# Earlier finishing of the spilled quarters, reordered loads and sums, and one evacuation less in a two-level Strassen matmul chain

## Chip, cores and metric

One Trainium2 chip, the kernel on one of its cores. The metric is the device time of one execution in microseconds. Before: 2193.71 us, the median of 3 runs (2193.57 to 2196.32).

## The reference

```python
f = relu(einsum('bld,ldf->bf', x, W_enc) + b_enc)      # x [2048,2,1024], W_enc [2,1024,4096]
x_hat = einsum('bf,lfd->bld', f, W_dec) + b_dec        # W_dec [2,4096,1024]
```

All of it is fp32. Both einsums are plain matrix products: 2048 x 2048 by 2048 x 4096, then 2048 x 4096 by 4096 x 2048.

## The kernel before, in words

**Two levels of Strassen-Winograd.** The work is four passes (`enc` 0 and 1, `dec` 0 and 1), each a square product of 2048. A pass is cut into quadrants and computed by seven outer products of 1024, in the order O1, O7, O2, O6, O4, O5, O3; there are 28 outer products, u = 0 to 27. An outer product is again cut into quarters and computed by seven inner products of 512, positions 0 to 6, so there are 196 products, q = 7u + position. An inner product is 48 matmuls of 512 columns on PE, in two halves (c = 0, 1) of 24: four tiles n, two contraction slices k, and three terms for fp32 accuracy (a_hi w_hi, a_lo w_hi, a_hi w_lo, L793 to L795).

**Operands.** Each outer product has four quarters of A ("11", "12", "21", "22") and four of W in SBUF slots (`a_raw`, `w_raw`, six slots of 1 MiB each). An outer operand such as S2 or T4 is a chain: SP loads a first term (L403), ScalarE negates it where the recipe says so (L598), and GpSimd adds a second term by an accumulating DMA (`add_term`, L469). Operands used again later are kept in DRAM (`keep`, L476). "Chained" operands have such a second term (S3, S2, S1, S4 of `enc` 0 and of `dec`, and T3, T2, T4, T1); "unchained" ones are plain loads. Inside an outer product the DVE makes the inner sums S3, S2, S1, S4 (L660, L665, L670, L672) and T3, T2, T4, T1 (L681, L686, L691, L693) in place.

**Steps.** Every engine walks the same list of steps, written out by hand; step q prepares product q while PE still works on earlier ones. In step q ScalarE makes `a_hi` (L553) and `w_hi` (L556) of each half, evacuates product q - 1 where it starts a fresh quarter (L576), runs `finish` jobs (L587: bias and Relu on a quarter, four calls of 512 columns) and negations. Each half's buffers are a ring of three. The DVE makes `a_lo` (L633) and `w_lo` (L641), the inner sums, and adds the other evacuations onto a quarter of the output (L718). All engines are in order, and so are the DMA queues of SP and GpSimd.

**Outputs.** Output quarters lie in `quarter0` (MAIN) and `quarter1` (OTHER). In the encoder passes the result of O7 (called P7 here) is written to DRAM (`spilled`) and added later, by an accumulating DMA of GpSimd (`add_spilled`, L484), onto two outputs: C21, finished after O4 (u = 4 and 11), and C22, which lies complete in MAIN after O6 and O7 and is finished during O3 (u = 6 and 13). Each of them is four quarters. `SPILLED_AT` says in which step GpSimd issues the add; `OUTPUT_AT` says in which step ScalarE runs `finish`, and SP stores the quarter to `f_raw` (L412) one step later. The next pass writes MAIN afresh from u = 7 and 14 on, so its evacuations wait for those stores (`wait_stored`).

**Loads.** SP issues the loads of outer product u + 1 during u: A11, W11 and W12 at position 0, the others at positions 3 and 4. SP waits for semaphores only ahead of the loads at positions 0, 3 and 4, for slots that are kept, and for stores. `NEG_AT` says when ScalarE negates which quarter: 2 x position means the end of that position's step, 2 x position - 1 means between its two halves.

**Start and tail.** The first product has four small pieces. In step 1 the DVE makes S3, S2, T3, T2 in this order. After the last product the DVE evacuates it onto a quarter (L718, two calls), then joins the loaded output with MAIN (L740) and adds the same banks again to that (L747, four calls), each of which releases a store.

Of the kernel before, what the change touches and what calls it, by code (L numbers as in the profile page):

```python
# [25 lines left out]
O1, O7, O2, O6, O4, O5, O3 = range(7)  # L26
# [9 lines left out]
POSITIONS = 7  # L36
# [57 lines left out]
def adds_spilled(u):  # L94

    (kind, _), o = what(u)
    return {O4: OTHER, O3: MAIN}.get(o) if kind == "enc" else None


def recipe(u, side):  # L100
    (kind, half), o = what(u)
    name = OUTER[o][side]
    if kind == "enc" and half == 1 and name[0] == "S":
        return name, (name, False, [])
    return name, RECIPES[name]
# [29 lines left out]
def counts():  # L135

    first, terms_before, terms, kept, kept_before = {}, {}, {}, {}, {}
    for side, slots in ((0, A_SLOTS), (1, W_SLOTS)):
        loads, adds, keeps = [0] * slots, [0] * slots, [0] * slots
        for u in range(OUTERS):  # L140
# [13 lines left out]
FIRST, TERMS_BEFORE, TERMS, KEPT, KEPT_BEFORE = counts()  # L154


NEG_AT = {(0, "11"): (-1, 2), (1, "11"): (-1, 3), (1, "12"): (-1, 4), (0, "21"): (-1, 6),
          (0, "12"): (-1, 8), (1, "22"): (-1, 9), (0, "22"): (-1, 10), (1, "21"): (-1, 11)}
NEG_ORDER = sorted(((u + NEG_AT[side, b][0]) * 2 * POSITIONS + NEG_AT[side, b][1], list(NEG_AT).index((side, b)), u, side, b)
                   for u in range(OUTERS) for side, b in NEG_AT if recipe(u, side)[1][1])  # L160
# [55 lines left out]
def output_steps():  # L216

    at = {}
    for u in range(OUTERS):
        (kind, half), o = what(u)  # L220
        for how, b, c in outputs_of(u):
            for s in SUBS:
                if (u, s) == LAST_BLOCK:
                    continue
                evac = u * POSITIONS + LAST_PART[s] + 1
                if adds_spilled(u) == b:
                    step = (evac if o == O4 else u * POSITIONS + SUB_OF.index(s) + 1) + 5
                else:
                    step = evac if o == O7 else evac + 1
                at.setdefault(step, []).append((u, how, b, c, s))  # L230
    return at
# [7 lines left out]
for u_ in range(OUTERS):  # L239
    for s_ in SUBS:  # L240
        if adds_spilled(u_) is not None:
            at_ = u_ * POSITIONS + (LAST_PART[s_] if adds_spilled(u_) == OTHER else SUB_OF.index(s_)) + 2
            SPILLED_AT.setdefault(at_, []).append((u_, s_))
STEPS = PRODUCTS + 12

# [1 line left out]
def build(nc, xT, w_enc, b_enc, w_dec, b_dec, out):  # L247
# [9 lines left out]
    with ExitStack() as ctx:  # L257
# [46 lines left out]
        def slot(side, u, b):  # L304
            return raw[side][:, SLOT[side][u][b], :]
# [7 lines left out]
        def chunks(u, pos):  # L313

            return 2 * (u * POSITIONS + pos + 1)
# [4 lines left out]
        def wait_loaded(eng, side, u, b):  # L320
            i = SLOT[side][u][b]
            eng.wait_ge(loaded[side][i], FIRST[side, u, b])
            if recipe(u, side)[1][2]:
                eng.wait_ge(term_added[side][i], TERMS[side, u, b])
# [9 lines left out]
        def wait_kept(eng, side, u, b):  # L334
            if is_kept(u, side):
                eng.wait_ge(kept[side][SLOT[side][u][b]], KEPT[side, u, b])
# [56 lines left out]
        @block.sync  # L393
        def _(sp):
            def load(u, side, b):
                if u >= OUTERS:
                    return
                name, (term, _, _) = recipe(u, side)
                s = SLOT[side][u][b]
                wait_source(sp, u, side, term, b)  # L400
                if KEPT_BEFORE[side, u, b]:
                    sp.wait_ge(kept[side][s], KEPT_BEFORE[side, u, b])
                sp.dma_start(raw[side][:, s, :], source(u, side, term, b)).then_inc(loaded[side][s], 16)  # L403

            def store(u, how, b, c, s):
                if how == FINISH:
                    sp.wait_ge(finished, FINISHED[u, b, s])
                else:
                    wait_complete(sp, u, b, s)
                i, j = AT[s]  # L410
                to = spilled[u // len(OUTER), i, j, :, :] if how == SPILL else result(u, c, s)
                sp.dma_start(to, part(b, s)).then_inc(stored[b][s], 16)  # L412

            for k in range(KT):
                cols = slice(k * N, (k + 1) * N)
                sp.dma_start(a_raw[:, 0, cols], xT[0, 0, 0, 0, :, cols]).then_inc(piece_loaded[0][k] if k < KT - 1 else loaded[0][0], 16)
            for side, b in ((0, "12"), (1, "21"), (0, "21"), (1, "12"), (1, "22"), (0, "22")):
                load(0, side, b)
            for step in range(STEPS):
                u, pos = divmod(step, POSITIONS)  # L420
                v = u + 1
                if pos == 0:
                    if u >= 1 and v < OUTERS:
                        sp.wait_ge(a_split, chunks(u - 1, 6))
                        sp.wait_ge(w_split, chunks(u - 1, 6))
                    load(v, 0, "11")
                    load(v, 1, "11")
                    load(v, 1, "12")
                if pos == 3 and v < OUTERS:
                    sp.wait_ge(a_summed, SUMS_EACH * u + S4)  # L430
                    sp.wait_ge(a_split, chunks(u, 2))
                    load(v, 0, "21")
                    sp.wait_ge(a_split, chunks(u, 3))
                    load(v, 0, "12")
                    sp.wait_ge(w_split, chunks(u, 3))
                    load(v, 1, "22")
                if pos == 4 and v < OUTERS:
                    sp.wait_ge(a_split, chunks(u, 4))
                    load(v, 0, "22")
                    sp.wait_ge(w_split, chunks(u, 4))  # L440
                    load(v, 1, "21")
                for job in OUTPUT_AT.get(step - 1, []):
                    if job[1] in (FINISH, STORE, SPILL):
                        store(*job)
                if step == PRODUCTS - 5:
                    sp.wait_ge(a_split, chunks(OUTERS - 2, 6))
                    wait_stored(sp, UNDER[OUTERS - 1, "12", LAST_BLOCK[1]][0], LAST_BLOCK[1], UNDER[OUTERS - 1, "12", LAST_BLOCK[1]][1])
                    sp.dma_start(tail()[0], tail()[1]).then_inc(tail_loaded, 16)
            store_tail(sp, 0)
            for i in range(2):  # L450
                sp.wait_ge(tail_stored[i], 16 * NT // 2)
            for b in range(2):
                for s in SUBS:
                    wait_stored(sp, b, s, STORED[OUTERS - 1, b, s])
# [171 lines left out]
        def _(dve):  # L626
# [16 lines left out]
            def make_lo_first(c):  # L643
                for h in range(KT // 2):
                    k = c * (KT // 2) + h
                    at, cols = slice(h * N, (h + 1) * N), slice(k * N, (k + 1) * N)
                    for side, hi, lo, made, split in ((0, a_hi, a_lo, a_hi_made, a_split), (1, w_hi, w_lo, w_hi_made, w_split)):
                        dve.wait_ge(made if h else piece_hi[side], c + 1)
                        dve.tensor_tensor(lo[:, c, at], raw[side][:, 0, cols], hi[:, c, at].bitcast(f32), ALU.subtract).then_inc(split if h else piece_lo[side], 1)

            def sum_a(u, pos):
                a11, a12, a21, a22 = (slot(0, u, b) for b in A_BLOCKS)
                g = raw[0][:, A_SLOT[u]["G"], :]
                made = SUMS_EACH * u
                if pos == (0 if u > 0 else 1):
                    wait_loaded(dve, 0, u, "21")
                    if u > 0:
                        wait_kept(dve, 0, u - 1, "22")
                        dve.wait_ge(a_split, chunks(u - 1, 5))
                    dve.tensor_tensor(g, a11, a21, ALU.subtract).then_inc(a_summed, 1)  # L660
                if pos == 1:
                    wait_loaded(dve, 0, u, "22")
                    wait_kept(dve, 0, u, "21")
                    dve.wait_ge(a_summed, made + S3)
                    dve.tensor_tensor(a21, a22, g, ALU.subtract).then_inc(a_summed, 1)  # L665
                if pos == 2:
                    wait_kept(dve, 0, u, "11")
                    dve.wait_ge(a_summed, made + S2)
                    dve.wait_ge(a_split, chunks(u, 1))
                    dve.tensor_tensor(a11, a21, a11, ALU.add).then_inc(a_summed, 1)  # L670
                    wait_kept(dve, 0, u, "12")
                    dve.tensor_tensor(a12, a12, a21, ALU.subtract).then_inc(a_summed, 1)  # L672
# [48 lines left out]
            for step in range(PRODUCTS + 1):  # L721
                if step < PRODUCTS:
                    u, pos = divmod(step, POSITIONS)
                    if step == 0:
                        make_lo_first(0)
                        make_lo_first(1)
                    else:
                        make_lo_a(step, 0)
                        make_lo_w(step, 0)
                        make_lo_a(step, 1)  # L730
                    if step == 1:
                        make_lo_w(step, 1)
                    sum_a(u, pos)
                    if step > 1:
                        make_lo_w(step, 1)
                    sum_w(u, pos)
                if step > 0 and not BY_ACT[step - 1]:
                    evacuate(step - 1)
            dve.wait_ge(tail_loaded, 16)
            dve.tensor_tensor(tail()[0], tail()[0], part(MAIN, LAST_BLOCK[1]), ALU.add).then_inc(tail_joined, 1)  # L740
# [85 lines left out]
```

## Time and profile before

| what | value |
|---|---|
| median of 3 runs | 2193.71 us |
| the profiled execution | 2194.2 us |
| its span, first to last instruction | 2192.4 us, granted clock 0.992 |
| PE busy | 2150.4 us, 98% |
| DVE, ScalarE busy | 1779.8 us, 1111.3 us |
| DMA | 531.07 MB, mean 242 GB/s |

An engine's busy time is the sum over its instructions. With PE busy for 98% the only time to be had is what PE idles, what it works at the lower clock, and what lies before its first and after its last product.

### The profile page before, as it was taken

The numbers are of one execution on the slowest core, as the hardware profiler recorded it, in microseconds if no ns is written. First come the engines' busy times: TensorE is split into PE (matmuls) and PEld (weight loads), VectorE is DVE, ScalarE is ACT, GpSimd is POOL, SyncE is SP. The second block draws the span as 40 slices with busy tenths as digits, with TensorE's granted clock in tenths as the row PEclk, the third lists the DMA queues.
The fourth block names the chain that finished last, engine by engine and source line by source line (L and its number), as shares of the span: only waits on it lengthen the run. The fifth ranks groups of instructions, "written<-read, shape, count | busy, mean of one in ns | idle before, by whom it ended". The sixth has DMA issues, their size and how long they took to land.

```text
span 2192.4 us, 23248 instructions
## 1 busy us (share of the span) xinstructions
PE 2150.4 (98%) x9428; PEld 1775.7 (81%) x9428; DVE 1779.8 (81%) x1346; ACT 1111.3 (51%) x1113; POOL 174.5 (8%) x227
## 2 busy tenths in 40 slices
PE   8999999999999999999998999999999999899998
PEld 6888888888878888888877888888888888788886
DVE  7679888988777888898866788889887878788986
ACT  4645644555554454554556455456536444344442
POOL 0101101100000000100011010011001011101000
PEclk9999999999999999999999999999999999999999
DMA  9958987997766775864789699699758899979953
GB/s 302 330 216 255 344 241 218 298 311 226 261 200 218 226 241 160 203 204 152 257 251 314 263 289 340 201 231 251 194 207 248 282 247 298 296 203 253 250 134 72
DMA packets 74410, 531.07 MB, mean 242 GB/s; under 512 B 8512, under 2 KB 8512, under 8 KB 10048
## 3 DMA queue, kind: packets, MB, share of 16 engines
q0 software_dynamic: 32112, 233.85, 45.5%
q1 hardware_dynamic: 41040, 294.14, 34.3%
q10 hardware_dynamic: 1152, 1.60, 0.2%
q8 instruction: 75, 1.23, 0.2%
q14 instruction: 31, 0.25, 0.0%
HBM read 370.17 MB, written 159.38 MB: 242 GB/s over the span
## 4 chain that ended last, share of the span: by engine, by line
PE 91%; DMA 4%; DVE 2%; ACT 2%; issue 1%; SPq 0%; POOL 0%; DVEq 0%; POOLq 0%; ACTq 0%
PE ps L793 30%; PE ps L795 30%; PE ps L794 30%; DMA f_raw<-quarter 2%; DMA f_sum<-a_raw 1%; DMA a_raw<-xT 1%; ACT quarter L587 1%; DVE w_lo L641 0%; ACT a_hi L553 0%; ACT a_raw L598 0%; SPq L403 0%; ACT w_raw L598 0%; DVE a_lo L633 0%; DVE a_raw L670 0%; DVE quarter L718 0%
## 5 line engine op out<-in xcount | busy, mean ns | idle before, releaser
L793 PE MATMUL ps<-a_hi,w_hi 128*128 128x512 f32 x3120 | 1218.5, 391 | 31.4 <-DVE w_lo L641 17.6
L794 PE MATMUL ps<-a_lo,w_hi 128*128 128x512 f32 x3120 | 1216.9, 390 | 0.0
L795 PE MATMUL ps<-a_hi,w_lo 128*128 128x512 f32 x3120 | 1216.8, 390 | 0.0
L553 ACT ACTIVATE a_hi<-a_raw 128x1024 fp32r<-128x1024 f32 x390 | 412.8, 1058 | 757.8 <-PE ps L795 743.4
L633 DVE TENSOR_TENSOR a_lo<-a_raw,a_hi 128x1024 fp32r<-128x1024 f32 x390 | 476.6, 1222 | 317.8 <-ACT a_hi L553 317.8
L793 PEld LDWEIGHTS ps<-a_hi,w_hi 128*128 128x128 f32 x3120 | 587.7, 188 | 158.1 <-issue 36.3
L795 PEld LDWEIGHTS ps<-a_hi,w_lo 128*128 128x128 f32 x3120 | 587.6, 188 | 122.5
L794 PEld LDWEIGHTS ps<-a_lo,w_hi 128*128 128x128 f32 x3120 | 587.8, 188 | 122.0
L641 DVE TENSOR_TENSOR w_lo<-w_raw,w_hi 128x1024 fp32r<-128x1024 f32 x390 | 476.3, 1221 | 22.4 <-ACT w_hi L556 22.4
L556 ACT ACTIVATE w_hi<-w_raw 128x1024 fp32r<-128x1024 f32 x390 | 408.2, 1047 | 137.3 <-DVE w_raw L693 54.6
L718 DVE TENSOR_TENSOR quarter<-ps,quarter 128x1024 f32<-128x1024 f32 x328 | 389.9, 1220 | 45.9 <-PE ps L795 45.9
L576 ACT ACTIVATE quarter<-ps 128x1024 f32<-128x1024 f32 x64 | 65.0, 1025 | 82.2 <-PE ps L795 58.2
L598 ACT ACTIVATE w_raw<-w_raw 128x2048 f32<-128x2048 f32 x48 | 91.5, 1906 | 25.0 <-DMA w_raw<-w_dec 12.4
L598 ACT ACTIVATE a_raw<-a_raw 128x2048 f32<-128x2048 f32 x36 | 68.8, 1910 | 48.1 <-DMA a_raw<-xT 14.6
L587 ACT ACTIVATE quarter<-quarter,b_enc_cols 128x512 f32<-128x512 f32 x128 | 81.2, 709 | 0.0
L665 DVE TENSOR_TENSOR a_raw<-a_raw 128x2048 f32<-128x2048 f32 x28 | 64.1, 2290 | 10.0 <-DMA f_sum<-a_raw 4.0
L681 DVE TENSOR_TENSOR w_raw<-w_raw 128x2048 f32<-128x2048 f32 x28 | 64.0, 2286 | 4.0 <-DMA w_raw<-w_dec 4.0
L469 POOL DMA_DIRECT2D a_raw<-f_raw x32 | 27.8, 870 | 487.5 <-ACT a_raw L598 425.8
L693 DVE TENSOR_TENSOR w_raw<-w_raw 128x2048 f32<-128x2048 f32 x28 | 64.2, 2292 | 1.0
L691 DVE TENSOR_TENSOR w_raw<-w_raw 128x2048 f32<-128x2048 f32 x28 | 64.2, 2293 | 0.0
L672 DVE TENSOR_TENSOR a_raw<-a_raw 128x2048 f32<-128x2048 f32 x28 | 64.1, 2290 | 0.0
L670 DVE TENSOR_TENSOR a_raw<-a_raw 128x2048 f32<-128x2048 f32 x28 | 64.1, 2289 | 0.0
(31 smaller groups left out, 367.0 us busy)
## 6 DMA issues: line engine op xcount, KB each, us to landing
w_raw<-w_dec SPq DMA_DIRECT2D x40, 1024.0 KB, 12.6
w_raw<-w_enc SPq DMA_DIRECT2D x39, 1024.0 KB, 14.8
w_raw<-w_enc POOLq DMA_DIRECT2D x32, 1024.0 KB, 11.3
w_sum<-w_raw POOLq DMA_DIRECT2D x32, 1024.0 KB, 16.6
w_raw<-w_sum SPq DMA_DIRECT2D x32, 1024.0 KB, 11.3
f_raw<-quarter SPq DMA_DIRECT2D x32, 1024.0 KB, 12.6
a_raw<-f_raw SPq DMA_DIRECT2D x32, 1024.0 KB, 9.4
a_raw<-f_raw POOLq DMA_DIRECT2D x32, 1024.0 KB, 13.2
```

The lines of the kernel that those rows point to most:

```text
L553: act.activation(a_hi[:, r, :], slot(0, u, A_OF[pos])[:, cols], ACT.Copy).then_inc(a_hi_made, 1)
L556: act.activation(w_hi[:, r, :], slot(1, u, W_OF[pos])[:, cols], ACT.Copy).then_inc(w_hi_made, 1)
L576: act.activation(part(to, s)[:, cols], ps[q % 2 * PAIRS + n][:, :], ACT.Copy).then_inc(act_evacs, 1)
L587: act.activation(tile, tile, ACT.Relu, bias=b_enc_cols[:, at:at + 1]).then_inc(finished, 1)
L598: act.activation(slot(side, u, b), slot(side, u, b), ACT.Copy, scale=-1.0).then_inc(negated, 1)
L633: dve.tensor_tensor(a_lo[:, r, :], slot(0, u, A_OF[pos])[:, cols], a_hi[:, r, :].bitcast(f32), ALU.subtract).then_inc(a_split, 1)
L641: dve.tensor_tensor(w_lo[:, r, :], slot(1, u, W_OF[pos])[:, cols], w_hi[:, r, :].bitcast(f32), ALU.subtract).then_inc(w_split, 1)
L691: dve.tensor_tensor(b21, b21, b11, ALU.subtract).then_inc(w_summed, 1)
L718: dve.tensor_tensor(part(to, s)[:, cols], ps[q % 2 * PAIRS + n][:, :], part(before, s)[:, cols], ALU.add).then_inc(dve_evacs, 1)
L793: pe.matmul(bank, w_hi[:, r, w], a_hi[:, r, x], start=start, stop=False, skip_group_check=True)
L794: pe.matmul(bank, w_hi[:, r, w], a_lo[:, r, x], start=False, stop=False, skip_group_check=True)
L795: last = pe.matmul(bank, w_lo[:, r, w], a_hi[:, r, x], start=False, stop=stop, skip_group_check=True)
```

## The change

```diff
-NEG_AT = {(0, "11"): (-1, 2), (1, "11"): (-1, 3), (1, "12"): (-1, 4), (0, "21"): (-1, 6),
+NEG_AT = {(0, "11"): (-1, 2), (1, "11"): (-1, 3), (1, "12"): (-1, 4), (0, "21"): (-1, 7),
...
                 if adds_spilled(u) == b:
-                    step = (evac if o == O4 else u * POSITIONS + SUB_OF.index(s) + 1) + 5
+                    step = (evac if o == O4 else u * POSITIONS + SUB_OF.index(s) + 1) + 3
...
-            at_ = u_ * POSITIONS + (LAST_PART[s_] if adds_spilled(u_) == OTHER else SUB_OF.index(s_)) + 2
+            at_ = u_ * POSITIONS + (LAST_PART[s_] if adds_spilled(u_) == OTHER else SUB_OF.index(s_)) + 1
...
+            def load_first(u, chained):
+                for side, b in ((0, "11"), (1, "11"), (1, "12")):
+                    if u < OUTERS and bool(recipe(u, side)[1][2]) == chained:
+                        load(u, side, b)
...
-                    load(v, 0, "11")
-                    load(v, 1, "11")
-                    load(v, 1, "12")
+                    load_first(v, True)
+                if pos == 2:
+                    load_first(v, False)
...
+            def s3(u):
...
+            def s2(u):
...
                     if step == 1:
                         make_lo_w(step, 1)
-                    sum_a(u, pos)
-                    if step > 1:
-                        make_lo_w(step, 1)
-                    sum_w(u, pos)
-                if step > 0 and not BY_ACT[step - 1]:
+                        s3(u)
+                        sum_w(u, pos)
+                        s2(u)
+                    else:
+                        sum_a(u, pos)
+                        if step > 0:
+                            make_lo_w(step, 1)
+                        sum_w(u, pos)
+                if 0 < step < PRODUCTS and not BY_ACT[step - 1]:
                     evacuate(step - 1)
```

`s3` and `s2` hold the two sums and the waits that stood in `sum_a`. So: ScalarE negates quarter A21 of the next outer product half a step later; GpSimd issues the adds of P7 one step earlier in its own list; ScalarE finishes the eight quarters of each encoder pass that get P7 two steps earlier, and SP stores them two steps earlier; unchained first loads stand at position 2 of SP's list; in step 1 the order is S3, T3, T2, S2; and the last product is no longer evacuated onto a quarter.

## Rows read from the trace of the kernel before

**Rows 1.** The page: busy time (share) and count; DMA queues with packets, MB, share.

```profile
PE 2150.4 (98%) x9428; PEld 1775.7 (81%) x9428; DVE 1779.8 (81%) x1346; ACT 1111.3 (51%) x1113; POOL 174.5 (8%) x227
...
q0 software_dynamic: 32112, 233.85, 45.5%
q1 hardware_dynamic: 41040, 294.14, 34.3%
```

**Rows 2.** PE's waits near 36, 579, 611, 1122, 1158, 1887 us: total, times, longest.

```profile
PE ps L793 <- issue: 5.6, 1, 5.6
...
PE ps L793 <- DVE w_lo L641: 1.2, 1, 1.2
...
PE ps L793 <- DVE w_lo L641: 4.6, 1, 4.6
...
PE ps L793 <- DVE w_lo L641: 2.4, 1, 2.4
...
PE ps L793 <- DVE w_lo L641: 7.9, 1, 7.9
...
PE ps L793 <- issue: 7.8, 1, 7.8
```

**Rows 3.** Windows: length, busy (count) of PE, PEld, DVE, ACT, POOL; PEclk, DMA share, GB/s.

```profile
1158.00:1161.50 3.50, 3.50 (x9) 2.73 (x10) 2.33 (x3) 3.50 (x6) 0.86 (x1) 0.50 1.06 248
...
1111.30:1202.00 90.70, 79.45 (x338) 64.03 (x337) 58.60 (x44) 54.16 (x54) 12.21 (x17) 0.96 1.02 313
```

**Rows 4.** Timeline of DVE and ACT in step 1: start, length, instruction [idle before, releaser].

```profile
27.14 2.29 DVE L665 TENSOR_TENSOR a_raw<-a_raw 128x2048 f32<-128x2048 f32 x1 [3.16 <-DMA a_raw<-xT]
...
29.61 1.92 ACT L598 ACTIVATE a_raw<-a_raw 128x2048 f32<-128x2048 f32 x1 [7.65 <-DMA a_raw<-xT]
```

**Rows 5.** The chain that ended last, 560 to 613 us; then ACT's timeline there.

```profile
562.79 4.55 ACT quarter L587 x8
...
586.45 19.54 DMA f_raw<-quarter
...
606.01 1.94 ACT L576 ACTIVATE quarter<-ps 128x1024 f32<-128x1024 f32 x2 [12.46 <-DMA f_raw<-quarter]
```

**Rows 6.** The chain that ended last, 1102 to 1200 us.

```profile
1103.84 4.56 ACT quarter L587 x8
...
1110.65 0.94 ACT a_hi L553
...
1120.96 1.14 DVE w_lo L641
...
1129.31 21.43 DMA f_raw<-quarter
...
1168.94 25.82 DMA f_sum<-a_raw
```

**Rows 7.** GpSimd's timeline: the add of P7's last quarter in u = 14.

```profile
1115.18 1.22 POOL L484 DMA_DIRECT2D quarter<-spilled  x1
```

**Rows 8.** Timelines of GpSimd and ACT, u = 4 to 5; landing of that P7 add.

```profile
387.98 1.24 POOL L484 DMA_DIRECT2D quarter<-spilled  x1
...
DMA to landing us min/median/max: 30.0/30.0/30.0
...
406.01 1.90 ACT L598 ACTIVATE a_raw<-a_raw 128x2048 f32<-128x2048 f32 x1
409.54 1.07 ACT L553 ACTIVATE a_hi<-a_raw 128x1024 fp32r<-128x1024 f32 x1 [1.62 <-PE ps L795]
```

**Rows 9.** Timelines of SP and ACT in u = 24.

```profile
1855.94 9.35 SPq L403 DMA_DIRECT2D w_raw<-w_sum  x2
...
1884.52 1.06 ACT L556 ACTIVATE w_hi<-w_raw 128x1024 fp32r<-128x1024 f32 x1 [15.13 <-DMA w_raw<-w_dec]
```

**Rows 10.** DVE's timeline at the end.

```profile
2183.37 1.23 DVE L718 TENSOR_TENSOR quarter<-ps,quarter 128x1024 f32<-128x1024 f32 x1 [1.40 <-PE ps L795]
...
2186.83 2.48 DVE L747 TENSOR_TENSOR a_raw<-ps,a_raw 128x512 f32<-128x512 f32 x4
```

More of the change, by code:

```diff
@@ L649, in make_lo_first @@
                         dve.tensor_tensor(lo[:, c, at], raw[side][:, 0, cols], hi[:, c, at].bitcast(f32), ALU.subtract).then_inc(split if h else piece_lo[side], 1)
+            def s3(u):
+                a11, a21, g = slot(0, u, "11"), slot(0, u, "21"), raw[0][:, A_SLOT[u]["G"], :]
+                wait_loaded(dve, 0, u, "21")
+                if u > 0:
+                    wait_kept(dve, 0, u - 1, "22")
+                    dve.wait_ge(a_split, chunks(u - 1, 5))
+                dve.tensor_tensor(g, a11, a21, ALU.subtract).then_inc(a_summed, 1)
+            def s2(u):
+                a22, a21, g = slot(0, u, "22"), slot(0, u, "21"), raw[0][:, A_SLOT[u]["G"], :]
+                wait_loaded(dve, 0, u, "22")
+                wait_kept(dve, 0, u, "21")
+                dve.wait_ge(a_summed, SUMS_EACH * u + S3)
+                dve.tensor_tensor(a21, a22, g, ALU.subtract).then_inc(a_summed, 1)
             def sum_a(u, pos):
-                a11, a12, a21, a22 = (slot(0, u, b) for b in A_BLOCKS)
-                g = raw[0][:, A_SLOT[u]["G"], :]
+                a11, a12, a21 = (slot(0, u, b) for b in ("11", "12", "21"))
                 made = SUMS_EACH * u
[L655 to L660, printed above, removed]
+                if pos == 0 and u > 0:
+                    s3(u)
                 if pos == 1:
[L662 to L665, printed above, removed]
+                    s2(u)
                 if pos == 2:
@@ L732, in _ @@
                         make_lo_w(step, 1)
-                    sum_a(u, pos)
-                    if step > 1:
-                        make_lo_w(step, 1)
-                    sum_w(u, pos)
-                if step > 0 and not BY_ACT[step - 1]:
+                        s3(u)
+                        sum_w(u, pos)
+                        s2(u)
+                    else:
[4 more added lines that the diff above has]
+                if 0 < step < PRODUCTS and not BY_ACT[step - 1]:
                     evacuate(step - 1)
```

## The prediction, made blind

> **What bounds the kernel now.** The page first: PE is busy for 2150.4 us of 2192.4 [rows 1], so 42 us can be had at most, and an edit on another engine counts only where PE waits for it. PE's 9428 matmuls make 0.228 us each, so a product of 48 takes 10.9 us and one of its halves 5.45. PE's own waits come next [rows 2]; there are few. The large ones I call A (5.6 us, outer product u = 0), B (1.2, u = 7), C (4.6, u = 7), D (2.4, u = 14), E (7.9, u = 14) and G (7.8, u = 24); a small one in u = 15, about 1 us, is F. After E PE ran at the lower of its two levels: 9 matmuls in 3.5 us [rows 3] where 15.4 fit, 1.5 us lost. I count the same 1.5 for C, whose stall is shorter. Third, the chain of waits says what ended each. C: ScalarE sat idle 12.46 us for the store of a quarter, which SP issued at 586.45 and which took 19.54 us [rows 5]; E is the same in u = 14, with 21.43 us [rows 6]. B and D begin with eight `finish` calls in a row, 4.55 and 4.56 us on ScalarE [rows 5, 6], after which `a_hi`, `a_lo`, two sums and `w_lo` follow without a pause until PE gets its half. A is the DVE's row of sums in step 1 [rows 4]. G is a wait for the last accumulating DMA of outer product 24 (idle 15.13 us on ScalarE) [rows 9]. After PE's last matmul 9.0 us are left [rows 10].
>
> **P7 onto C22, finish two steps sooner: C, E, B, D.** The eight calls in step 50 are C22's "21" and C12's "12" together; the new steps put C22's four at 46, 48, 49 and 52, so step 50 has four calls and step 51 none (u = 14 alike: 95, 97, 98, 101). Four calls are 2.3 us. *B* (1.2) is shorter than that and goes; next there is PE itself. *D*: the negation of A11 (1.9) stands behind the calls, so the chain there is the later one; the 2.3 us come off it, and I take D down by 2.3, with a trace of it left. Step 49 now has eight calls in B's place: 2.3 us more on ScalarE, but the DVE has two evacuations and a 2.29 us sum there and is later than `a_hi`; I price it at nothing, and at 2.3 in the bad case, twice.
>
> *C and E*: the store was late because `finish` ran in step 51 and SP then stood at step 52, whose loads wait for products of u = 7; only behind them came the store. In step 49 the calls begin one product, 10.9 us, ahead of step 50's (562.79), and eight of them are done by 557. No load stands ahead of the store any more. Even at the 21.43 us of the longest store [rows 6] it lands at 578, and ScalarE wants it at 593.5 (606.01 less 12.46) [rows 5]. In u = 14 the same count gives 1119 against some 1139. Both stalls go whole: C 4.6 + 1.5 = 6.1, E 7.9 + 1.5 = 9.4. The last quarter of C22 is stored at step 53 instead of 55 and wanted at 56; it was in time before.
>
> P7's add needs no earlier place for three quarters of four: GpSimd already stood waiting for the evacuation. The fourth was queued behind the add for A11 of u = 15, whose negation ended at 1110.6 [rows 6], and went out at 1115.18 [rows 7]; now it stands a step ahead of that add and goes out before the crowded stretch.
>
> **The same edit in u = 4: a new wait, H.** C21 of the first pass has its adds in a stretch where GpSimd's queue is full. The add for quarter "22" was issued at 387.98 and landed 30.0 us later, at 418.0 [rows 8]. Its new place is one `keep` earlier in that queue. A 1 MiB transfer takes 998 us / 223 = 4.5 us of all 16 DMA engines in the software queue (45.5% of 2192.4 us, 233.85 MB) and 2.7 us in the hardware one [rows 1]; one `keep` less is 2.7 to 4.5 us, so it lands at 413.5 to 415.3, and I take 415. `finish` of this quarter now stands in step 36, where ScalarE arrives at 406.0 [rows 8]. It waits 9 us, finishes (2.3) and negates A11 (1.9, formerly at 406.01), so `a_hi` of product 37 starts at 419.2 instead of 409.54. From such an `a_hi` to the end of the second half's `w_lo` it is 1122.1 - 1110.6 = 11.5 us in D [rows 6], 9.7 without the negation within: 428.9. The row at 409.54 starts when PE begins product 36 (its ring buffer comes free then), so PE wants that half 1.5 products, 16.3 us, later, at 425.8. *H costs 3.1 us; I take 3.5*, since `w_hi` and the kept A12 come later too. Below: nothing, if the add lands by 411. Above: 6, if it gains nothing in the queue. Quarters "21" and "12" then wait less, for their places have room. In u = 11 the adds met an emptier queue and I count nothing.
>
> **F: the crowded stretch.** From 1111 to 1202 us the DMA engines are full, share 1.02 [rows 3]: 24 transfers for u = 15 (loads, adds, keeps), stores, P7's last quarter. With D and E gone PE comes 11.7 us sooner to product 106, whose operands were already about 1 us late (F). What leaves the stretch is P7's add and one store, 4.5 + 2.7 = 7.2 us, and it starts four calls (2.3) sooner: 2.2 us stay as a wait. A `keep` that took 25.82 us [rows 6] is next on that chain, and moves with it. The adds are dearer than the mean of their queue, which has cheap keeps in it. So I take 1.3 us of new loss; bounds 1 gained and 6 lost. The Trainium skill ("DMA: Bandwidth & Descriptors", section "Queues, rings and completion order") says that a DMA engine serves in turn the queues for which it has work. By that the store that leaves SP's queue gives GpSimd's nothing while SP's is still occupied; the sum would be 2.7 us higher. The rows of one stretch full from end to end don't tell the two apart.
>
> **A: sums in step 1.** The DVE idled 3.16 us for A22, then made S2, T3, T2 [rows 4]. W's loads were issued ahead of A22's, so T3 now fills the idle time, with T2 behind it and S2 from about 29.2. S2 ends at 31.5 instead of 29.4, which `a_hi` doesn't feel: ScalarE negates until 31.53 [rows 4]. `a_lo` starts at 32.6 instead of 33.9 (27.14 and three sums of 2.25). The DVE then works back to back until the second half. Gain 1.3; bounds 0 (the full DMA queues of u = 0 take it back in u = 1) and 3.0 (the slow clock ends sooner).
>
> **Tail.** Now: last matmul 2183.35, then an evacuation, the join, four sums to 2189.31 [rows 10]. Changed: the join lies under the last product, the fourth sum starts at 2183.4 and takes 0.62 to 0.69. Gain 5.2; the store behind it, 3.1 us, is as before. Bounds 4.5 and 5.5.
>
> **Loads at position 2.** SP waits for nothing between positions 0 and 2 unless a store stands there. In u = 24 none does: the unchained A11 was issued first, now it goes behind two W loads that kept SP until 1865.3 [rows 9], still ahead of the landing at 1884.5 that G waits for. Total work ahead of that landing is the same. G: nothing; bounds 2.7 gained (a hardware transfer leaves) and 2 lost. **A21's negation** half a step later lets `a_hi` of position 4 start 1.9 us sooner and holds GpSimd's add, with those queued behind it, 1 to 4 us; in the full stretches the queue has work meanwhile. Nothing; up to 2 lost.
>
> **Sum.** Gains A 1.3, B 1.2, C 6.1, D 2.3, E 9.4, tail 5.2: 25.5. Losses H 3.5, F 1.3: 4.8. Net 20.7 us. Span 2192.4 - 20.7 = 2171.7; the execution has 1.8 us around it (2194.2), so 2173.5; the median of the runs lies 0.5 below that execution: 2173.0 us.
>
> **Rivals.**
> *1. The queues take it back.* In u = 15, and in u = 1, the landing stays where it was but for the 7.2 us, and keeps in the queue add to it: F 6 instead of 1.3, A 0, H 6: 2173 + 4.7 + 1.3 + 2.5 = 2181. For it: share 1.02 over 91 us. Against: fewer transfers in it.
> *2. Nothing new is late.* H and F fall away and A11's move eases G by 2.7: 2173 - 3.5 - 1.3 - 2.7 = 2165.5. Against: the 30 us landing.
> *3. The change doesn't do what it says*: the stores go out sooner but SP, in order, still holds C22's third quarter behind a load. C and E stay: 2173 + 15.5 = 2188.5. Against: step 50 has no load.
> *4. Slower.* ScalarE waits for P7's add in u = 4, with everything behind it. H grows one for one with the landing beyond 412; all gains are used up from a landing at 412 + 24 = 436, that is 48 us after issue. For 60 us H is 36 less the 3.5: about 2197. Against: the 30.0 us seen there [rows 8], with one transfer more ahead.
>
> **Numbers.** Forecast 0.55 (own range 2167 to 2178), rival 1 0.20, rival 2 0.13, rival 3 0.05, rival 4 0.05, no change 0.02. Range 2164 to 2182. A change of less than 0.2% (4.4 us) can't be told from none: faster 0.91, same 0.04, slower 0.05.
>
> **What would show it.** Right: no wait of ScalarE's evacuation (L576) for `f_raw<-quarter`; PE's waits near 579, 611 and 1158 us gone; the last L747 within 1 us of the last matmul; a wait of ScalarE's L587 for `quarter<-spilled` near 405, with a PE wait of 2 to 4 us near 418; G as before. Wrong: C or E still there, H above 6, or PE waits at the start of other outer products.

## The result and the profile after

2183.47 us, the median of 6 runs (2182.54 to 2184.18), against 2193.90 for the kernel before (6 runs beside it). Ratio 0.9949, 95% interval 0.9936 to 0.9962. In a second comparison, with new runs of both, 2181.80 against 2194.17, ratio 0.9939 (0.9927 to 0.9952). So the change gains 10 to 12 us where 20.7 were forecast, and the time lies above my range (2164 to 2182) in the first comparison and 0.2 us inside it in the second. The profiled execution of the first has a span of 2180.7 us; that of before had 2192.4.

The page of the changed kernel, for [rows 1] (busy us, share and count; then from the groups: count, busy us, mean ns, idle before and its releaser):

```profile
PE 2151.3 (99%) x9428; PEld 1776.1 (81%) x9428; DVE 1778.2 (82%) x1344; ACT 1111.6 (51%) x1113; POOL 174.6 (8%) x227
...
L593 ACT ACTIVATE quarter<-quarter,b_enc_cols 128x512 f32<-128x512 f32 x128 | 81.2, 709 | 9.0 <-DMA quarter<-spilled 9.0
L670 DVE TENSOR_TENSOR a_raw<-a_raw 128x2048 f32<-128x2048 f32 x28 | 64.0, 2286 | 8.9 <-DMA x_sum<-a_raw 4.5
```

PE's waits of the changed kernel (us in total, times, longest), for [rows 2]. The first two are of the whole run; then, in order, the stretches 25 to 45 us (A), 255 to 280 (u = 3), 412 to 436 (u = 5, H), 1105 to 1130 (D), 1175 to 1200 (u = 15, F) and 1338 to 1360 (u = 17):

```profile
PE ps L810 <- issue: 21.0, 6, 7.8
PE ps L810 <- DVE w_lo L647: 3.3, 5, 1.0
...
PE ps L810 <- issue: 4.3, 1, 4.3
...
PE ps L810 <- DVE w_lo L647: 1.0, 1, 1.0
PE ps L810 <- issue: 1.0, 1, 1.0
...
PE ps L810 <- issue: 4.0, 1, 4.0
...
PE ps L810 <- DVE w_lo L647: 0.6, 1, 0.6
...
PE ps L810 <- issue: 3.0, 1, 3.0
...
PE ps L810 <- DVE w_lo L647: 1.4, 2, 1.0
PE ps L810 <- issue: 1.0, 1, 1.0
```

The stretches near 579, 611 and 1158 us have no row any more: B, C and E are gone. New are rows at 1.0 us in u = 3 and u = 17, and H and F are larger than priced.

Waits alone don't add up to the time, since PE also loses after a wait. So I count differently from here on: in PE's timeline I take the starts of the half products (24 matmuls, 5.44 us in a steady stretch), and a stretch has lost the time between two of these starts less 5.44 us for each half between them. In us:

| kernel | A | u=1 | u=3 | H, u=5 | B | C | D | E | F, u=15 | u=17 | G, u=24 |
|---|---|---|---|---|---|---|---|---|---|---|---|
| before | 8.9 | 0.0 | 0.0 | 0.0 | 1.5 | 6.5 | 3.5 | 10.0 | 1.2 | 0.0 | 10.4 |
| changed | 7.3 | 1.0 | 2.8 | 5.6 | 0.0 | 0.0 | 0.9 | 0.0 | 4.9 | 3.2 | 10.8 |
| changed, second | 7.5 | 0.2 | 2.4 | 5.0 | 0.0 | 0.0 | 0.9 | 0.0 | 4.3 | 2.7 | 10.3 |

D and E are divided at the start of product 102 here. The sum falls from 42.0 to 36.5; 0.7 us more come from an earlier start of product 1 (18.96 us instead of 19.65; in the other profiles of the changed kernel and its variants, whose code is the same up to there, from 18.83 to 20.05, so it is the luck of one execution), and 5.6 from the tail: the last matmul ends 9.1 us ahead of the span's end before and 3.5 after. Together 11.8 us, and the spans differ by 11.7.

### The profile page after: what moved, and what is told of

Its sections match the earlier page's. It is cut to its first block, busy times and chain, and to the rows that moved or that the text cites. A ratio compares the mean times of both kernels' runs of the same rounds, so it can differ in the third digit from the quotient of the medians.

```text
span 2180.7 us, 23245 instructions
## 1 busy us (share of the span) xinstructions
PE 2151.3 (99%) x9428; PEld 1776.1 (81%) x9428; DVE 1778.2 (82%) x1344; ACT 1111.6 (51%) x1113; POOL 174.6 (8%) x227
## 4 chain that ended last, share of the span: by engine, by line
PE 84%; DMA 6%; DVE 6%; issue 3%; ACT 1%; SPq 0%; POOL 0%; DVEq 0%; POOLq 0%; ACTq 0%
PE ps L810 28%; PE ps L812 28%; PE ps L811 28%; DMA f_sum<-a_raw 1%; DMA quarter<-spilled 1%; DVE w_lo L647 1%; DMA x_sum<-a_raw 1%; DVE quarter L731 1%; DVE a_lo L639 1%; DMA w_raw<-w_enc 1%; DMA a_raw<-x_sum 1%; DVE a_raw L685 1%; DMA a_raw<-xT 1%; DMA a_raw<-f_sum 1%; DVE a_raw L683 1%
## 5 line engine op out<-in xcount | busy, mean ns | idle before, releaser
L670 DVE TENSOR_TENSOR a_raw<-a_raw 128x2048 f32<-128x2048 f32 x28 | 64.0, 2286 | 8.9 <-DMA x_sum<-a_raw 4.5
L694 DVE TENSOR_TENSOR w_raw<-w_raw 128x2048 f32<-128x2048 f32 x28 | 64.0, 2285 | 2.5 <-DMA w_raw<-w_dec 1.8
L706 DVE TENSOR_TENSOR w_raw<-w_raw 128x2048 f32<-128x2048 f32 x28 | 64.2, 2292 | 1.0
L699 DVE TENSOR_TENSOR w_raw<-w_raw 128x2048 f32<-128x2048 f32 x28 | 64.0, 2285 | 0.0
L704 DVE TENSOR_TENSOR w_raw<-w_raw 128x2048 f32<-128x2048 f32 x28 | 64.0, 2284 | 0.0
## 6 DMA issues: line engine op xcount, KB each, us to landing
a_raw<-f_raw POOLq DMA_DIRECT2D x32, 1024.0 KB, 13.5
```

## Experiments

Each kernel is the changed one with the edit shown, but for one that starts from the kernel before; each was timed beside the kernel before, whose median was 2195.19, 2194.17 and 2195.64 us in the three groups. Where a run is compared with the changed kernel, both medians of that kernel are meant (2183.47 and 2181.80). The kernel before moved by 1.7 us from group to group, so such a difference can be off by as much; only the runs of 5 and 6 share a group with the second of the two.

**1. The negation of A21 back in its place.**

```diff
-(0, "21"): (-1, 7)
+(0, "21"): (-1, 6)
```

> The changed kernel with A21 negated half a step sooner, where it stood before the change; all else as changed. Theory 1 (the negation): at 203.9 us A21 of u = 3 has landed, but ScalarE negates it only at 205.76, behind a w_hi that waits for T1, and GpSimd's add goes out at 207.97 into a queue that has run dry; in u = 17 the same with 1282.64, 1286.18 and 1288.69. The 1.9 and 3.5 us are passed down the queue to the keep of A21, for which S2 waits. So PE's new waits at products 22 to 24 (2.7 us) and 120 to 122 (3.1 us) go, and the time is 2183.5 - 5.8 = 2177.7, perhaps 0.8 less if u = 1 is of the same kind. The later a_hi of position 4 costs nothing. Theory 2 (the loads at position 2): A11's load behind a store is what shifted the queues; then nothing changes here, 2183.5. Theory 3 (PE is ahead of a full DMA system and waits for it anyway): nothing changes either.

2174.78 us, ratio 0.9909 (0.9896 to 0.9923), against 0.9949 and 0.9939 for the changed kernel: 7 to 9 us come back. By stretch: u = 17 lost 0.0 instead of 2.7 to 3.2, u = 3 1.3 instead of 2.4 to 2.8. Windows of the changed kernel (length, then busy us and count of PE, PEld, DVE, ACT, POOL, then PE's clock, DMA share, GB/s):

```profile
1283.00:1290.00 7.00, 7.00 (x33) 5.79 (x32) 7.00 (x6) 4.83 (x6) 0.89 (x1) 1.00 0.84 349
```

and of this one:

```profile
1283.00:1290.00 7.00, 7.00 (x32) 5.81 (x31) 7.00 (x8) 4.23 (x5) 1.23 (x2) 1.00 1.01 269
```

The share before the last number is the point: 0.84 against 1.01. PE was 3.1 us ahead in this run's profile, and shifted by that its share is 1.03 (1280 to 1287). In the changed kernel the DMA engines ran partly empty at the start of a stretch that is full for the next 70 us. Timelines of the changed kernel, ScalarE, then GpSimd (start, us, instruction, idle before and its releaser):

```profile
1285.21 1.06 ACT L562 ACTIVATE w_hi<-w_raw 128x1024 fp32r<-128x1024 f32 x1 [2.17 <-DVE w_raw L706]
1286.18 1.90 ACT L604 ACTIVATE a_raw<-a_raw 128x2048 f32<-128x2048 f32 x1
...
1288.69 0.89 POOL L475 DMA_DIRECT2D a_raw<-f_raw  x1 [14.61 <-ACT a_raw L604]
```

and GpSimd with the negation in its old place:

```profile
1281.57 0.89 POOL L475 DMA_DIRECT2D a_raw<-f_raw  x1 [10.70 <-ACT a_raw L604]
```

Half a step later is not the length of a negation. The new place stands behind `w_hi` of position 4, and this one waits for T1, the last sum of the DVE (idle 2.17 us). GpSimd has nothing to issue until the negation, 14.61 us instead of 10.70. What is lost there is passed down its in-order queue: the chain of waits of the changed kernel from there to product 121 (start, us, what) has

```profile
1290.88 12.63 DMA a_raw<-f_sum
...
1303.53 1.93 ACT a_raw L604
...
1310.59 27.79 DMA f_sum<-a_raw
...
1338.58 0.12 DVE a_raw L670
```

The keep of A21 lands at 1338.38, S2 (L670) has waited for it, and the two halves of product 121 and one of 120 start late. Against the start of product 120 on PE the keep lands 2.2 and 1.8 us late in the two profiles of the changed kernel and 1.2 us early with the negation back; in the kernel before it is 2.0 us early, and 1.9 late in run 2, which has the late negation and nothing else. The theory had said 2177.7. The time gained (7 to 9 us) is more than these two stretches explain (3.8 to 4.7); the rest of this profile's difference lies in u = 15, u = 24 and u = 1, which I can't tie to the negation.

**2. The same edit alone on the kernel before.**

```diff
-(0, "21"): (-1, 6)
+(0, "21"): (-1, 7)
```

> The kernel before with one edit alone: A21 negated half a step later. Theory 1: in u = 3 the add of A21 went out at 207.44 with the queue empty since 206.9, so a later negation is passed on whole: about 1.9 us of new PE wait at products 22 to 24, where the slack was 0.7; in u = 17 the queue had work until 1296.8, two us after the add at 1294.7, so little is passed on. Time 2193.9 + 1 to 2 = 2195 to 2196. Theories 2 and 3: no change, 2193.9, with no wait at product 23.

2200.53 us, ratio 1.0024 (1.0014 to 1.0034): 5.3 us slower, where 1 to 2 were expected. PE lost 2.4 us in u = 3 and 2.9 in u = 17, where both were zero. So this edit makes these waits by itself, with no other part of the change. GpSimd's add of A21 in u = 3, in the kernel before and in this one:

```profile
207.44 0.88 POOL L469 DMA_DIRECT2D a_raw<-xT  x1 [13.87 <-ACT a_raw L598]
...
209.44 0.89 POOL L469 DMA_DIRECT2D a_raw<-xT  x1 [15.48 <-ACT a_raw L598]
```

The transfer ahead of it in the queue had landed at 206.87 and 207.47, so the queue was empty for 0.6 us before and for 2.0 us here. My exception for u = 17 was wrong: the add went out at 1301.70, after the queue had emptied at 1301.48. I had shifted it by the length of a negation (1.9 us); it moved by 3.6 beside the 3.4 that PE was late by then. The queue stood empty for only 0.2 us there, so an empty queue alone doesn't account for the 2.9 us: the add landed 6.0 us after its old time (1311.22 instead of 1305.20), 2.7 more than PE's own delay, and the DMA share was 0.84 from 1296 to 1303 us, against 1.05 in the same stretch of the kernel before (1293 to 1300). How the delay is divided between the queue and the transfers beside it stays open.

**3. The first loads back at position 0.**

```diff
-                    load_first(v, True)
-                if pos == 2:
-                    load_first(v, False)
+                    load(v, 0, "11")
+                    load(v, 1, "11")
+                    load(v, 1, "12")
```

> The changed kernel with all three first loads at position 0 again in their old order; all else as changed. Theory 1 (the negation of A21 makes the waits of u = 3 and u = 17): nothing moves but 0.4 us in u = 24, 2183 to 2184. Theory 2 (the moved loads make them): those waits go, 2177.7. Theory 3 (full DMA): 2183.5, no change.

2180.17 us, ratio 0.9935 (0.9922 to 0.9947). The waits stay: 2.6 us in u = 3, 2.8 in u = 17. The rival is out. The time is 2.8 us under the 2183 of theory 1 and 1.6 under the changed kernel's second median; the intervals overlap (0.9939, 0.9927 to 0.9952, there), so the place of these loads has no effect that can be told from none.

**4. C21's adds and finishes back in their places.**

```diff
-                    step = (evac if o == O4 else u * POSITIONS + SUB_OF.index(s) + 1) + 3
+                    step = evac + 5 if o == O4 else u * POSITIONS + SUB_OF.index(s) + 4
...
-            at_ = ... (LAST_PART[s_] if adds_spilled(u_) == OTHER else SUB_OF.index(s_)) + 1
+            at_ = ... (LAST_PART[s_] + 2 if adds_spilled(u_) == OTHER else SUB_OF.index(s_) + 1)
```

> The changed kernel with C21's adds and finishes (u = 4 and u = 11) where they stood before: adds at +2, finish at +5; C22's stay at +1 and +3. Theory: the wait of ScalarE for the spilled quarter goes and with it all of H, 5.6 us, while B, C, D and E stay gone: 2183.5 - 5.6 = 2177.9. Rival: PE comes 5.6 us sooner into u = 7 and u = 15, whose transfers don't come sooner; what H cost is then waited for later, wholly or in part, 2179 to 2183.5.

2175.20 us, ratio 0.9912 (0.9897 to 0.9927). H is 0.0; u = 15 lost 3.7 us and u = 24 10.5, no more than in the changed kernel. PE came 5.4 us sooner to the wait in u = 15 (product 105) and 7.2 us sooner to that in u = 24 (product 168), and got the operands 6.1 and 7.2 us sooner: a full stretch begins with loads that SP issues when PE lets buffers go, so it moves with PE. The gain is 6.6 to 8.3 us by the medians, of which H explains 5.0 to 5.6.

**5. The changed kernel once more, and both edits undone.** The diffs of 1 and 4 together.

> The changed kernel once more, unchanged, beside the others on their chip, so that differences of 2 us can be read. If the waits of its profile are those of the code: 2183 to 2185, with u = 3 and u = 17 at 2.7 and 3.1 us lost, H at 5.6 and F at 3 to 5. If part of them is the luck of one execution (PE started product 1 at 18.96 us there, at 19.4 to 19.7 in the three variants, and u = 1 then lost 0.55 in it alone; F was 4.9 there, 3.2 to 3.7 in them), these two move and u = 3, u = 17 and H don't.

> The changed kernel with both edits undone that cost time: A21 negated in its old place, and C21's adds and finishes (u = 4, u = 11) in their old places. Theory (the two losses lie in different stretches and add up): 2175.2 - 5.8 = 2169.4, with nothing left of the new waits but F. Rival (PE sooner into u = 15 and u = 24, whose transfers are bound by the DMA engines, gives it back there): F and G grow by what was won, 2173 to 2175.

The changed kernel: 2181.8, 1.2 us under what was expected. H (5.0), F (4.3), u = 3 (2.4) and u = 17 (2.7) are there again, so they belong to the code; u = 1 is 0.2 instead of 1.0. Both undone: 2171.49 us, ratio 0.9893 (0.9880 to 0.9907), 10.3 us less; the stretches u = 3 (0.5), H (0.0) and u = 17 (0.0) account for 9.6. F and G stay (4.9 and 10.7). So the two losses add up, though 2171.5 lies between the two forecasts, 2.1 us from the first and 1.5 from the second.

**6. What H is made of.** C21's adds and finishes apart: adds at +2 with finish at +3, then adds at +1 with finish at +5.

```diff
+                    step = evac + 3 if o == O4 else u * POSITIONS + SUB_OF.index(s) + 4
+            at_ = ... LAST_PART[s_] + 2 ...
...
+                    step = evac + 5 if o == O4 else u * POSITIONS + SUB_OF.index(s) + 4
+            at_ = ... LAST_PART[s_] + 1 ...
```

> The changed kernel with C21's adds back at +2 and its finishes left at +3. H is then ScalarE's wait for the landing alone. In the changed kernel the moved add of quarter 11 held GpSimd's queue for 5.9 us at 345 (keep of A11 at 351.99 instead of about 345, DMA share 0.78 in 340 to 350) and the add of quarter 22 landed at 418.09. Theory A (the early adds cost the queue as much as they gain): the landing is again at 418 to 420 and H 5 to 6 us, time 2183 to 2184. Theory B (my own pricing in the prediction, one keep sooner is 3 us sooner): without the earlier place it lands at 421 and H is 8 to 9 us, time 2186 to 2187.

> The changed kernel with C21's adds left at +1 and its finishes back at +5. Both theories: ScalarE doesn't wait, H is gone. Theory A adds that holding GpSimd's queue in u = 4 delays the transfers for u = 5 by some 1 to 3 us; their last ones are needed in product 36 with a slack of about 1 us, so up to 2 us may be lost there: 2175.2 (finish and add both at their old places) to 2177. Theory B: 2175.2.

2182.52 us (0.9933 to 0.9958 of before), H 7.7; and 2176.69 us (0.9902 to 0.9929), H 0.0. H is the finish's doing alone, and the earlier add makes it 2 to 2.7 us smaller: the landing was at 419.17 without it, 418.09 and 415.82 with it. By H theory B is nearer, by the time theory A; the 2 us can't be told apart in the medians. Both expectations took the DMA share of 0.78 from 340 to 350 us for the work of the moved adds. That isn't shown: in this fixed window the share goes with how late PE is by then, 0.95 in the kernel before and 0.97 in run 1, where PE is 0.2 us ahead of it, against 0.77 in run 4 (adds in their old places, PE 1.8 us late), 0.67 in run 2 (no edit but the negation, PE 2.7 late) and 0.61 in the second kernel here (PE 3.2 late). With the window moved by PE's lateness it is 0.93 or 0.94 in the changed kernel and in the last three. ScalarE in the changed kernel, for [rows 8]:

```profile
408.28 1.05 ACT L562 ACTIVATE w_hi<-w_raw 128x1024 fp32r<-128x1024 f32 x1
418.12 2.56 ACT L593 ACTIVATE quarter<-quarter,b_enc_cols 128x512 f32<-128x512 f32 x4 [8.79 <-DMA quarter<-spilled]
420.59 1.90 ACT L604 ACTIVATE a_raw<-a_raw 128x2048 f32<-128x2048 f32 x1
422.39 1.04 ACT L559 ACTIVATE a_hi<-a_raw 128x1024 fp32r<-128x1024 f32 x1
```

and windows of it, once PE has its operands again, behind H and, the third, behind F; then, behind F too, run 3 and run 8:

```profile
425.90:428.90 3.00, 2.98 (x7) 2.42 (x8) 3.00 (x2) 3.00 (x6) 0.00 (x0) 0.50 1.05 380
425.90:432.80 6.90, 6.88 (x24) 5.64 (x25) 6.90 (x5) 4.72 (x7) 0.00 (x0) 0.78 1.05 294
...
1182.10:1189.30 7.20, 7.15 (x25) 5.79 (x25) 5.88 (x4) 3.47 (x4) 0.00 (x0) 0.76 1.02 429
...
1181.50:1187.40 5.90, 5.67 (x25) 4.41 (x25) 4.59 (x4) 3.39 (x4) 0.00 (x0) 1.00 1.01 426
...
1184.00:1192.40 8.40, 8.40 (x25) 6.65 (x26) 6.83 (x5) 3.54 (x5) 0.00 (x0) 0.64 1.01 423
```

Granted clock 0.50, the lower of the two levels, after a PE that had stood 4.0 us: 24 matmuls take 6.9 us instead of 5.44. By the starts of the halves H is 4.15 of waiting and 1.5 of slow clock (3.3 and 1.7 in the second profile). Behind F it is the same, 0.76 over 7.2 us. But the price of the clock is no constant. F's stall was 2.8 us in run 3, and the granted clock stayed at 1.00 behind it; it was 2.6 us in the second profile of the changed kernel, and the clock fell (0.78 over 7.0 us); it was 3.0 us in run 8, and the half behind it took 8.4 us at 0.64, 2.95 more than in a steady stretch. So stalls of 2.6 to 3.1 us were followed by losses of 0 to 2.95 us, and which of them comes isn't decided by the length of the stall alone.

**7. C22: what the finish does and what the add does.** First the finish back at +5 with the add at +1, then the add back at +2 with the finish at +3, for u = 6 and u = 13 only.

```diff
+                    step = evac + 3 if o == O4 else u * POSITIONS + SUB_OF.index(s) + 1 + 5
...
+            at_ = ... (LAST_PART[s_] + 1 if adds_spilled(u_) == OTHER else SUB_OF.index(s_) + 2)
```

> The changed kernel with C22's finishes (u = 6 and u = 13) back at +5; its adds stay at +1, C21's stay as changed. My step: the finish is what made the store late, since in step 51 it stood behind the loads of position 3 on SP; the earlier add gives it nothing. Then B, C, D and E come back (1.5, 6.5 and 13.5 us in the profile of before), F falls back from 3.7 to 4.9 to about 1.2, and the time is 2182.5 + 21.5 - 3 = 2201, perhaps less where E has shrunk with P7's add out of the full stretch. Rival: the earlier add alone empties the stretch enough for the store; then C stays at 6.5 but E shrinks to under 3, 2182.5 + 12 = 2194 or less.

2190.67 us, ratio 0.9977 (0.9968 to 0.9987), 7 to 9 us slower than the changed kernel, not 18, nor the 12 or less of the rival with its C of 6.5. B is back (1.5), D and E are 4.8 and 6.9 where the kernel before has 3.5 and 10.0, F is 0.0, and C is only 0.2. ScalarE still waits for the store, in u = 7 (this kernel's timeline) for

```profile
607.20 1.94 ACT L582 ACTIVATE quarter<-ps 128x1024 f32<-128x1024 f32 x2 [7.76 <-DMA f_raw<-quarter]
```

7.76 us instead of 12.46 [rows 5], and PE no longer feels it: the store, issued 5.9 us after its old time as PE itself was 5.9 late, took 14.9 us instead of 19.54. The add of P7's last quarter in u = 6 had landed at 570.17, where it had been 585.86, so what stood behind it in GpSimd's queue was that much further on when the store went out. So with the finish in its old place the earlier add is enough to remove C, which I had given to the finish. That it would do so in the kernel before, without the other edits, wasn't run.

> The changed kernel with C22's adds (u = 6 and u = 13) back at +2; its finishes stay at +3. My step: for three quarters GpSimd already stood waiting for the evacuation, so they don't care; the fourth of u = 13 goes out again behind A11's add at about 1112, lands some 17.7 us later, about 1130, and its finish in step 101 makes ScalarE wait there: loss 3 to 8 us in D's place or E's, time 2185 to 2190. In u = 6 nothing. Rival: the add's place doesn't matter as the store of that quarter is in time anyway: 2182.5, no change.

2188.42 us, ratio 0.9968 (0.9956 to 0.9980), 5 to 7 us slower. ScalarE waits in step 101 as said (this kernel's timeline), but D and E hardly notice (1.3 and 0.1); the loss is in F, 11.7 instead of 4.3 to 4.9, behind this wait of `w_hi`:

```profile
1129.19 2.56 ACT L593 ACTIVATE quarter<-quarter,b_enc_cols 128x512 f32<-128x512 f32 x4 [4.02 <-DMA quarter<-spilled]
...
1185.51 1.06 ACT L562 ACTIVATE w_hi<-w_raw 128x1024 fp32r<-128x1024 f32 x1 [15.38 <-DMA w_raw<-w_dec]
```

In the changed kernel that `w_hi` had waited

```profile
1179.73 1.06 ACT L562 ACTIVATE w_hi<-w_raw 128x1024 fp32r<-128x1024 f32 x1 [9.45 <-DMA w_raw<-w_dec]
```

and in the kernel before

```profile
1189.89 1.06 ACT L556 ACTIVATE w_hi<-w_raw 128x1024 fp32r<-128x1024 f32 x1 [6.24 <-DMA w_raw<-w_dec]
```

One transfer more in the full stretch makes that `w_hi` start 5.8 us later and its wait 5.9 us longer, and PE loses 6.8 to 7.4 us. ScalarE's 4.0 us are not what does it: GpSimd's queue never runs empty behind them, and the DMA share from 1108 to 1180 us is 1.01 in both kernels. So P7's add outside the stretch is worth more than the 4.5 us I gave it, and F is a property of the stretch: with D and E gone PE stands before its end sooner than its transfers can be done.

**8. S2 first in step 1, as before.**

```diff
                         s3(u)
-                        sum_w(u, pos)
                         s2(u)
+                        sum_w(u, pos)
```

> The changed kernel with S2 ahead of T3 and T2 again in step 1, as before the change. My step: A grows by 1.3 to 1.6 us (in the profile 8.9 to 7.3). Theory: the rest of u = 0 and u = 1 then waits less, since PE comes later to transfers that don't move (u = 1 lost 0.2 to 1.0 in the variants and nothing in the kernel before, u = 3 0.5 to 1.3 beyond what the negation explains); half to all of A's gain is not a gain: 2182.5 to 2184. Rival: the whole 1.5 is lost: 2184.

2183.04 us, ratio 0.9942 (0.9931 to 0.9954). A is 8.9 again, so the order is worth 1.4 to 1.6 us there; u = 1 loses nothing instead of 0.2 to 1.0. H and F are larger in this profile (6.2 and 6.1 us), both by the clock behind them and not by the waits (3.1 and 3.0 us). Whether the whole or half of it reaches the end can't be read: the medians differ by less than the two of the changed kernel.

**9. A version that beats both: both edits undone, and G's queue put in order.** In u = 23 GpSimd's accumulating store onto the output (5.9 us of its queue) stood ahead of four adds for u = 24. Beside the diffs of 1 and 4:

```diff
+                if (kind, half, o, s) == ("dec", 1, O2, "11"):
+                    step += 2
```

> A21's negation and C21's steps in their old places as in the run of both, and one new edit: in u = 23 the accumulating store of quarter 11 onto the output goes out two steps later, behind the add for W21 and the keep of A21 instead of ahead of A12's add. It took 5.9 us of GpSimd's queue (1836.07 to 1841.96 in the profile), and the queue has work from there to the landing for which w_hi of product 169 waits. Theory (G is a matter of order in GpSimd's queue): the landing comes 5.9 us sooner, G falls from 10.7 to about 5, 2171.5 - 5.5 = 2166. Rival (the loads of SP's queue fill the room, or the next wait, S2's for its keep, takes its place): G falls by 2 or less, 2170.

2166.77 us, ratio 0.9870 (0.9857 to 0.9883). ScalarE's wait in u = 24, for [rows 9], with both edits undone:

```profile
1867.90 1.06 ACT L562 ACTIVATE w_hi<-w_raw 128x1024 fp32r<-128x1024 f32 x1 [15.17 <-DMA w_raw<-w_dec]
```

and here:

```profile
1860.08 1.06 ACT L564 ACTIVATE w_hi<-w_raw 128x1024 fp32r<-128x1024 f32 x1 [9.42 <-DMA w_raw<-w_dec]
```

15.17 less 9.42 is 5.75, nearly the 5.9 us of the transfer that no longer stands ahead; G falls from 10.7 to 5.6. PE's longest wait there is 2.1 us instead of 7.8; 1.3 and 1.4 us ahead of the second halves of products 170 and 174 are new, and so is a loss of 0.9 in u = 25. The Trainium skill ("DMA: Bandwidth & Descriptors", section "Queues, rings and completion order") says of the queues of SP and ScalarE that on each DMA engine descriptors are consumed in ring order. GpSimd's queue, a software one, behaved alike in this run: the place in it was worth the transfer's own time.

## Why the prediction was wrong

The gains came as priced, or better:

| step | forecast | measured | |
|---|---|---|---|
| A | 1.3 | 1.4 to 1.6 | partly taken back in u = 1 (0.2 to 1.0) |
| B | 1.2 | 1.5 | |
| C | 6.1 | 6.5 | but either half of the edit does it |
| D and E | 11.7 | 12.6 | 13.5 before, 0.9 left |
| tail | 5.2 | 5.6 | |
| H | -3.5 | -5.0 to -5.6 | wait 3.3 to 4.15, slow clock left out |
| F | -1.3 | -3.1 to -3.7 | 1.2 to 4.3 and 4.9 |
| A21's negation: u = 3 and 17 | 0 | -5.1 to -6.0 | at most 2 had been allowed; up to 1.3 of it, in u = 3, stays without the edit |
| G | 0 | +0.1 to -0.4 | |

- **The step that failed is the last sentence of "Loads at position 2":** A21's negation "holds GpSimd's add, with those queued behind it, 1 to 4 us; in the full stretches the queue has work meanwhile. Nothing; up to 2 lost." The delay was right (3.5 us in u = 17) and the cover was not there. The queue had run empty in u = 3 by 206.9, half a microsecond ahead of an add at 207.44: the trace of before showed it, and I reasoned with the full stretches as a whole instead of the queue at that moment, once per outer product. In its place the runs showed two stretches, u = 3 and u = 17, in which the keep of A21 lands 2.8 to 4.2 us later against PE than in the kernel before. The edit alone costs 5.3 us (run 2), undoing it gives 7 to 9 back (run 1). With this term in its place the forecast would have been 2178 to 2179.
- **H was mis-sized.** The wait was priced at 3.5 and is 4.15 in the first profile and 3.3 in the second, so it was about right; the landing came at 418.1 and 417.0 instead of 415, of which 1.5 and 1.3 are PE's own delay by then. What was missing are the 1.5 to 1.7 us of matmuls at the lower clock behind it. I had counted just that for C and E, from [rows 3], and forgot it for a stall that the change makes.
- **F was mis-sized** in the same way: PE's wait was 3.0 us, then 1.5 or so at the lower clock (0.76 over the next 7.2 us). D and E gave 12.6 us where 11.7 were counted, and the landing came 10.2 sooner (1189.9 to 1179.7, of [rows 6]'s stretch), of which 0.8 is PE's lead on entering it: 9.4, as worked out (9.5), though by other shares, as run 7 puts P7's add alone at 5.8 to 5.9. The subtraction left 2.2 us, and I took 1.3; it should have been 3, and the clock behind it.
- **C went by another way than argued, too.** "GpSimd already stood waiting" for the first three quarters was right, "needs no earlier place" was not: the earlier add alone takes C away with the finish in its old place, and the late add costs 5 to 7 us in F (run 7). It doesn't show in the sum, as both halves were changed; that C came out near its price is luck as far as the mechanism goes.
- **Rival 1** (the queues take it back, 2181) is nearest by its number and not by its mechanism: A kept most of its gain, and a lead into a full stretch was not lost (run 4). What the queues took was the work of one edit that issues later, and of two stalls that were new. The 2197 of rival 4 doesn't follow from its line: H at 36 instead of 3.5 adds 32.5 us to 2173, which is 2205.5; nothing else was built on it.
- Of the signs named, "PE waits at the start of other outer products" is what came: products 22, 23, 120 and 121.

## What to carry over

Price a later issue into an in-order queue by what stands in that queue at that microsecond, for every repetition of the loop: two places, in u = 3 and u = 17, passed the delay on to the end of a full stretch. An instruction put half a step later in a list also takes over the waits of the instructions it is moved behind; add those, not its own length. And a stall that a change makes is priced like one that it removes, with a range for the clock behind it: about 1.5 us behind those of 3.0 and 4.0 us in the changed kernel, but 0 to 2.95 behind stalls of 2.6 to 3.1 us in its variants.

## What the runs showed of the hardware that was not expected

One transfer of 1 MiB less or more ahead in GpSimd's queue moved the last landing of a full stretch by 5.75 us beside PE's own lead (run 9) and, for P7's add, by 5.8 us, with 7 of PE's time (run 7), where the mean of that queue had said 4.5. A stall of 2.8 us left the granted clock at 1.00 in one profile, and one of 2.6 us was followed by 0.78 over 7.0 us in another (run 6). And two profiles of one code differ by up to 0.8 us in one stretch and 2.1 us in their span, so a term of 1 us is read from several profiles or not at all.
